# Loading the attention bias of one layer tile by tile instead of two heads at a time

## The diff under test

Each unit gets its own load, one head at a time, and its own place in the ring of 8,192 columns. `BIAS_IN_FLIGHT` goes from 8 pairs to 16 units, and `ROWS_FIRST` from 6 pairs to 12 units. A load waits for the last single unit whose columns it overwrites, and the add waits for its own unit's load. The bytes are the same; there are twice as many transfers for the bias. The ring still starts at column 0 with each turn of 32 units. By the new packing, units 27 to 31 of a turn take columns 0 to 2431; units 0 and 1 of the next turn (768 columns each) overwrite units 28 and 29 last, and unit 3 overwrites unit 31. In the packing before, pair 0 overwrites pair 12 (units 24 and 25) last, pair 1 overwrites pair 13, pair 3 pair 15.

```diff
--- before.py
+++ after.py
@@ -36,7 +36,7 @@
 WEIGHT_STEPS = ["norm_in", "norm", "folded", "k0n", "prod", "hi", "lo", "wx_zero"]
 
 
-HEAD_SLOTS, BIAS_IN_FLIGHT, ROWS_FIRST = 4, 8, 6
+HEAD_SLOTS, BIAS_IN_FLIGHT, ROWS_FIRST = 4, 16, 12
 ROW_SPACE = 8 * S
 
 
@@ -63,26 +63,26 @@
 
 def bias_places():
 
-    widths = [(TILES[k % NT] + 1) * P for k in range(2 * NT)]
+    widths = [(tile_of(u) + 1) * P for u in range(4 * NT)]
     places, at = [], 0
     for width in widths:
-        at = 0 if at + 2 * width > ROW_SPACE else at
+        at = 0 if at + width > ROW_SPACE else at
         places.append(at)
-        at += 2 * width
+        at += width
     last = []
-    for k, width in enumerate(widths):
-        before = [n for n in range(k - len(widths), k)
-                  if places[n] < places[k] + 2 * width and places[k] < places[n] + 2 * widths[n]]
-        last.append(max(before + [k - BIAS_IN_FLIGHT]))
+    for u, width in enumerate(widths):
+        before = [n for n in range(u - len(widths), u)
+                  if places[n] < places[u] + width and places[u] < places[n] + widths[n]]
+        last.append(max(before + [u - BIAS_IN_FLIGHT]))
     return places, last
 
 
 BIAS_AT, BIAS_AFTER = bias_places()
 
 
-def row_loads(k):
-
-    return 16 if TILES[k % NT] == 0 else 32
+def row_loads(n):
+
+    return 16 if tile_of(n) == 0 else 32
 
 
 SERIAL = count()
@@ -1244,7 +1244,7 @@
             def _(eng):
                 def first_bias():
                     for n in range(FIRST):
-                        load_bias(eng, t, bias, s["first"], n, n if bias is None else 0)
+                        load_bias(eng, t, bias, s["first"], n, n if bias is None else n % 2)
 
                 if bias is not None:
                     first_bias()
@@ -1635,18 +1635,17 @@
 
 def load_bias(eng, t, bias, sem, n, head):
 
+    one = bass.ds(head, 1)
     if bias is None:
-        one = bass.ds(head, 1)
         eng.dma_start(t["bias"][:, n * S:(n + 1) * S], t["bands"][one, :, :].rearrange("o p c -> p (o c)")).then_inc(sem, 16)
     else:
-        tile = TILES[n % NT]
+        tile = tile_of(n)
         width = (tile + 1) * P
-        both = bass.ds(head, 2)
-        to = t["bias"][:, BIAS_AT[n]:BIAS_AT[n] + 2 * width].rearrange("p (s c) -> p s c", c=width)
         if tile:
-            eng.dma_start(to[:, :, 0:width - P], bias[both, tile * P:(tile + 1) * P, 0:width - P].rearrange("s p c -> p s c")
-                          ).then_inc(sem, 16)
-        eng.dma_start(to[:, :, width - P:width], t["corners"][both, :, width - P:width].rearrange("s p c -> p s c")).then_inc(sem, 16)
+            eng.dma_start(t["bias"][:, BIAS_AT[n]:BIAS_AT[n] + width - P],
+                          bias[one, tile * P:(tile + 1) * P, 0:width - P].rearrange("o p c -> p (o c)")).then_inc(sem, 16)
+        eng.dma_start(t["bias"][:, BIAS_AT[n] + width - P:BIAS_AT[n] + width],
+                      t["corners"][one, :, width - P:width].rearrange("o p c -> p (o c)")).then_inc(sem, 16)
 
 
 def load_first_outputs(eng, t, c):
@@ -1677,7 +1676,7 @@
     EARLY, LATE = 5, 9 + LAG
     toeplitz = bias is None
     NBIAS = HEAD_SLOTS if toeplitz else BIAS_IN_FLIGHT
-    n_bias = HP * 2 if toeplitz else U // 2
+    n_bias = HP * 2 if toeplitz else U
 
     pieces, starts = [], []
     for u in range(U):
@@ -1685,7 +1684,7 @@
         starts.append(len(pieces))
         pieces += [(at, min(4, n - at)) for at in range(0, n, 4)]
     NPC = len(pieces)
-    assert NPC % 6 == 0 and n_bias % NBIAS == 0 and U % RING == 0 and NGRP % 2 == 0
+    assert NPC % 6 == 0 and U % NBIAS == 0 and U % RING == 0 and NGRP % 2 == 0
 
     def first(u):
         return u // U * NPC + starts[u % U]
@@ -1777,8 +1776,9 @@
                 def row_bias(place, ready, n):
                     if ready and n < ROWS_FIRST:
                         return
-                    place.wait(eng, "biased", 2 * BIAS_AFTER[n] + 2)
-                    load_bias(eng, t, bias, s[f"bias{n % NBIAS}"], n, place.turn * 2 * HP + 2 * unit(2 * n)[0])
+                    place.wait(eng, "biased", BIAS_AFTER[n] + 1)
+                    p, tile, side, width = unit(n)
+                    load_bias(eng, t, bias, s[f"bias{n % NBIAS}"], n, place.turn * 2 * HP + (2 * p + side))
 
                 def loads(place, ready):
                     if toeplitz:
@@ -1791,8 +1791,7 @@
                     for n in range(U):
                         if n % GU == 0:
                             queries(place, ready, n // GU)
-                        if n % 2 == 0:
-                            row_bias(place, ready, n // 2)
+                        row_bias(place, ready, n)
 
                 eng.wait_ge(t["q_stored"], t["q_stored_n"])
                 for g in range(2):
@@ -1900,10 +1899,10 @@
                     turn.wait(eng, "null_in", u // 2 + 1)
                     turn.wait(eng, "tr", first(u - RING + 1))
                     turn.wait(eng, "qk", u + 1)
-                    slot = (2 * p + side if toeplitz else u // 2) % NBIAS
-                    lo = (2 * p + side + 1) * S - width if toeplitz else BIAS_AT[u % U // 2] + side * width
+                    slot = (2 * p + side if toeplitz else u) % NBIAS
+                    lo = (2 * p + side + 1) * S - width if toeplitz else BIAS_AT[u % U]
                     if not toeplitz:
-                        turn.wait_loads(eng, f"bias{slot}", row_loads(u // 2) * n_bias // NBIAS, row_loads(u // 2) * (u // 2 // NBIAS + 1))
+                        turn.wait_loads(eng, f"bias{slot}", row_loads(u) * U // NBIAS, row_loads(u) * (u // NBIAS + 1))
                     elif (u // 2) % NT == 0:
                         turn.wait_loads(eng, f"bias{slot}", 16, 16 * (u // U + 1))
                     eng.tensor_tensor_reduce(
```

## The computation

```python
# layer 2, cut
xn = layernorm(x, g_in)
q = (xn @ Wq).reshape(b, n, H, DH).transpose(0, 2, 1, 3) * scale
k, v = split(xn @ Wkv)            # a null key and value are put ahead of them
sim = jnp.einsum('bhid,bjd->bhij', q, k)
sim = sim + concatenate([null_col, attn_bias], axis=-1)     # attn_bias: 16 x 1024 x 1024
sim = jnp.where(causal_mask, neg, sim)
sim = jnp.where(mask_p[:, None, None, :], sim, neg)
attn = jax.nn.softmax(sim, axis=-1)
out = jnp.einsum('bhij,bjd->bhid', attn, v)
x = x + layernorm(out.transpose(0, 2, 1, 3).reshape(b, n, INNER) @ Wo, g_out)
```

## Where the time went without the edit

| | before |
|---|---|
| median of 3 runs | 2135.28 us (2134.81 to 2137.88) |
| profiled execution | 2137.88 us, span 2136.1 us |
| TensorE busy | 1946.0 us, 91% of the span |
| VectorE busy | 1656.1 us, 78% |
| ScalarE busy | 1344.6 us, 63% |
| GpSimd busy | 1043.0 us, 49% |
| DMA | 339.35 MB, mean 159 GB/s |

### Profiler output for the unedited kernel

How to read it: one execution, slowest core, us unless ns; L and a number is a source line. 1 busy time by engine, 2 the same in 40 slices (tenths; PEclk the granted TensorE clock), 3 DMA queues, 4 the chain that set the end, 5 groups by cost and what they waited for, 6 DMA issues and landing times. The chain is left out here.

```text
span 2136.1 us, 39020 instructions
## 1 busy us (share of the span) xinstructions
PE 1946.0 (91%) x12122; PEld 1435.2 (67%) x12122; DVE 1656.1 (78%) x4090; ACT 1344.6 (63%) x2922; POOL 1043.0 (49%) x1310
## 2 busy tenths in 40 slices
PE   6998596999999998589999999985896999999988
PEld 5887474766666668466666666675664666666668
DVE  5777866888888876758888888858576888888857
ACT  2222675777777774247777777744585777777753
POOL 1443223666766652306666666613034666766633
PEclk9999697999999999899999999997897999999999
DMA  5640168333333343387889999840465433333333
GB/s 147 191 128 21 34 233 277 109 119 119 119 119 119 119 153 111 126 286 222 250 256 256 256 256 256 254 160 10 153 239 176 133 119 119 119 119 119 119 114 119
DMA packets 244232, 339.35 MB, mean 159 GB/s; under 512 B 24854, under 2 KB 150940, under 8 KB 244028
## 3 DMA queue, kind: packets, MB, share of 16 engines
q1 hardware_dynamic: 244028, 336.85, 51.0%
HBM read 250.62 MB, written 102.91 MB: 166 GB/s over the span
## 5 line engine op out<-in xcount | busy, mean ns | idle before, releaser
L1736 POOL TENSOR_SCALAR at_row<-at_row,at_inv 128x769 f32<-128x769 f32 (+7 forms) x384 | 695.7, 1812 | 405.7 <-DVE at_inv L1892 403.7
L1935 ACT ACTIVATE at_row<-at_row,at_nmax 128x769 f32<-128x769 f32 (+7 forms) x768 | 594.3, 774 | 208.6 <-DVE at_nmax L1909 201.5
L1909 DVE CUSTOM_DVE_ANT_0 at_row<-at_s,bias,at_row 128x768 f32<-128x768 f32 (+7 forms) x768 | 614.5, 810 | 44.1 <-PE at_s L1840 32.9
L1852 PE MATMUL at_t<-ident,at_row 128*128 128x128 f32 x3456 | 529.0, 280 | 2.0 <-ACT at_pt L1930 1.5
L1852 PEld LDWEIGHTS at_t<-ident,at_row 128*128 128x128 f32 x3456 | 389.3, 141 | 205.7 <-issue 111.3
L1839 PE MATMUL at_s<-k_hh,q_hl 128*128 128x512 f32 (+3 forms) x1152 | 460.7, 400 | 38.0 <-SPq L1800 33.6
L1867 PE MATMUL at_o<-at_pt,v 128*64 128x256 f32 (+3 forms) x2688 | 454.8, 454 | 1.7 <-DVE at_pt L1747 1.7
L1840 PE MATMUL at_s<-k_lp,q_h 65*128 65x512 f32 (+3 forms) x1152 | 392.9, 353 | 0.0
L1930 ACT ACTIVATE at_pt<-at_t 128x512 f32<-128x512 f32 (+2 forms) x576 | 308.5, 536 | 118.5 <-PE at_t L1852 115.7
L1747 DVE COPY at_pt<-at_t 128x384 f32<-128x384 f32 (+3 forms) x576 | 280.9, 488 | 116.4 <-PE at_t L1852 115.6
L1867 PEld LDWEIGHTS at_o<-at_pt,v 128*64 128x64 f32 x2688 | 160.7, 136 | 161.1 <-issue 96.2
(11 more groups left out here) (259 smaller groups left out, 2802.5 us busy)
## 6 DMA issues: line engine op xcount, KB each, us to landing
q_dram<-o_in SPq DMA_DIRECT2D x76, 512.0 KB, 4.4
bias<-bands_dram SPq DMA_DIRECT2D x64, 512.0 KB, 5.8
q_hl<-q_dram SPq DMA_DIRECT2D x96, 256.0 KB, 4.2
q_hl<-q_dram SPq DMA_DIRECT2D x192, 128.0 KB, 3.1
bands_dram<-brow_dram SPq DMA_DIRECT2D x2, 8192.0 KB, 32.5
bias<-corners_dram SPq DMA_DIRECT2D x128, 128.0 KB, 7.0
bias<-in_fside SPq DMA_DIRECT2D x16, 896.0 KB, 5.5
q_h<-q_dram SPq DMA_DIRECT2D x48, 256.0 KB, 4.8
```

Of the source, the lines that this page charges most:

```text
L1736: return eng.tensor_scalar(cells(u), cells(u), inv[:, u % RING:u % RING + 1], None, ALU.mult)
L1852: last = eng.transpose(t_ps[m % NTR][:, c * P:(c + 1) * P], weights(u)[:, here:here + P], t["ident"][:])
L1909: eng.tensor_tensor_reduce(out=weights(u), in0=s_ps[u % 2][:, 0:width], in1=bt[:, lo:lo + width], scale=-1.0, scalar=null_cell(u)[:, 0:1], ...
L1935: eng.activation(cells(u), cells(u), ACT.Exp, scale=-1.0, bias=nmax[:, i:i + 1], accum_out=rsum[:, i:i + 1]).then_inc(s["exp"], 1)
```

## Expected

The prediction took TensorE to set the pace in layer 2's attention. Its terms summed as 2135.3 - 0.5 + 1.5 = 2136.3 us; it predicted 2136.5 us, range 2132 to 2147 us.

## Measured

Slower: a run takes 0.52% more time than it did.

| | before | after |
|---|---|---|
| median | 2137.22 us (5 runs, 2134.81 to 2141.44) | 2148.65 us (5 runs, 2144.28 to 2151.23) |
| ratio | | 1.0052, 95% interval 1.0037 to 1.0068 |
| profiled execution, span | 2136.1 us | 2156.7 us |
| layer 2's attention, first bias add to the end of the last | 961.29 to 1388.73: 427.4 us | 965.56 to 1409.62: 444.1 us |
| span left behind it | 747.4 us | 747.1 us |

The changed kernel is 11.4 us slower. Its profiled execution (2158.51 us) is a long one of its kind, 9.9 us above the median; so the profile tells where the time went, and its 20.6 us of longer span are more than the typical loss. Of these, 16.6 us lie in layer 2's attention and 4.3 us ahead of it. All 22 executions of the changed kernel on record lie in two groups: 7 from 2144.0 to 2145.5 us and 15 from 2148.5 us up, none between.

The account below looks back on a forecast made before the run.

Parts of the forecast that it names:

- TensorE sets the pace, the DMA share of 0.91 costs nothing: Layer 2's attention: TensorE, busy 259.65 of 260 us, was said to bound it; DMA share 0.91 against layer 3's 0.37 costs nothing.
- What the change can give back is 0 to 1 us: Layer 2's attention: VectorE's waits on bias transfers, 4.3 + 0.2 us in 380 us, were counted as 0 to 1 us gain.
- Unit 0 may load after unit 28, 4 units ahead, and it just fits: Turn seam: lead falls from about 12 to 6.8 us; half a pair's load, estimated at 4 to 5 us, just fits.
- Elsewhere the lead grows: Bias loads away from the turn seam: more lead claimed, as the second 1024-column tile waits for unit 12 instead of 15.
- the sum: Whole kernel: 2135.3 - 0.5 + 1.5 = 2136.3 us, from which 2136.5 us was predicted.
- off the path as long as data land in time: Bias queue in the attention: about 30 more issues per turn were said to cost nothing if data land in time.
- The strongest way to slower: At 7 turn seams: corner blocks land some 2 us late each, 14 us in all, giving 2149 us; slower by over 0.2%: 0.28.
- 0 to 2 us for 11 more issues before the query stores: Ahead of the attention: 11 more load issues come before the first query stores, said to cost 0 to 2 us.
- 1.5 us for all that the change adds: Whole kernel: the forecast's one added cost, + 1.5 us, in its sum to 2136.3 us.

## Looking back

### Why the prediction was wrong

The forecast was no change, 2136.5 us with a range up to 2147. The measured median is 2148.65 us, 0.52% slower.

**The main cause.** A turn is 32 units, each one tile of one head, and the bias ring starts at column 0 again with every turn. The new packing puts the last units of a turn on these first columns, so that the first units of the next turn wait for them: unit 3 may load only once unit 31 has been added. The SP queue works in order, so the loads of units 3 to 7 (ten issues, 5.7 us), then six query loads and two output stores (5.6 us) all go out after that add, and the load of unit 8, the first 1024-column tile, comes last: 11.4 us after the add instead of 6.3 us in the kernel before, and 1.65 us before VectorE is free for it. VectorE then waits 1.8 to 4.1 us at each of the 7 seams (the places where one turn ends and the next begins), 21.1 us in all against 4.3 us before. With the ring restarted at 6912 columns instead of 8192, and not one transfer fewer, the kernel took 2137.95 us: 10.7 of the 11.4 us came back.

**"TensorE sets the pace, the DMA share of 0.91 costs nothing": right.** Before, TensorE was busy for 259.65 of 260 us. After, the mean DMA share is lower (0.83) and the stage slower; over the stage no bandwidth was missing. What has no slack is VectorE's lead on TensorE: the next logits need the buffer that the late add frees, and TensorE idled 10.2 us at that wait in 1010 to 1390 us, where it had 1.2.

**"What the change can give back is 0 to 1 us": about right, the true size up to 2.** With the restart at 6912 VectorE has at most 0.4 us of waits for the bias left, and the attention took 425.4 us against 427.4 before, in one profiled execution each.

**"Unit 0 may load after unit 28, 4 units ahead, and it just fits": right for units 0 to 7.** The leads of the first five shrank and no add waited for its bias: the 768- and 640-column tiles had 2.7 and 0.0 us of idle time in 380 us. At one seam of the changed kernel the load of unit 0 was issued at 1176.78 us and its add began at 1182.60 us, a lead of 5.8 us where 6.8 had been estimated. Over the stage one head's 320 KB landed in 3.6 us and its corner block in 5.0 us (medians), against the 4 to 5 us of the estimate.

**"Elsewhere the lead grows": this step failed, and with it the sum, which had no term for the end of a turn.** Leads were counted from the semaphore wait that a load has in the program to its use. Even by that count it was not so for units 1 to 4, which fell from 7 or 8 units to 4 or 5. By that count unit 8 was safe, since its own wait lies 16 units back and never binds. The lead that counts begins when the in-order queue reaches the load, and for unit 8, counted to the end of the add before it, it shrank from 6.75 to 1.65 us, as everything behind unit 3's wait was pushed back. Its corner block landed 3.1 us sooner than a pair's (4.7 against 7.8 us), and that made up for only a part of the 5.1 us; the wait at that seam grew by 2.0 us. The doubled issues were said to lie off the path as long as data land in time, in a queue that mostly waits for VectorE. That reading was wrong too: between 1110 and 1370 us the queue of the kernel before waited for VectorE 63.8 us and for TensorE 28.7 us, 36% of the time in all. At the end of a turn ten issues stand between unit 31's add and unit 8. The Trainium skill, page "DMA: Bandwidth & Descriptors", section "Anatomy of one DMA — SWDGE (gpsimd) path", says that a semaphore wait is taken by the issuing sequencer before dispatch, and not by the DMA engines; the trace agrees for the SP queue, with unit 8's transfer not issued before 1194.03 us although nothing of its own held it back. In the section "Issuing engines are not separate DMA queues" of that page the Trainium skill calls the time to initiate a DMA usually small beside the DMA. One is (0.43 to 0.49 us against 3.6 us); the ten in a row, with 5.6 us for the queries and stores, are not.

**The strongest way to slower: about the right size at the wrong tile.** The prediction named corner blocks of a turn's first unit that land 2 us late at each of 7 seams, 14 us, 2149 us. The loss does come once in each seam, and 11.4 us is near to it, but it comes at the ninth unit, through the queue's order and not through slow landing; that the sizes are alike is luck. Slower by over 0.2% was given 0.28, and the range ended 1.65 us below what came.

**"0 to 2 us for 11 more issues before the query stores": not settled.** The sum has 1.5 us for all that the change adds and does not say what beside these issues is in it. The first bias add came 4.3 us later in the changed kernel's profile, 2.3 us later with the ring restarted at 6912, 2.5 us later with it restarted at 6656 and 10 units loaded first, but only 0.2 us later where the pairs were loaded as two transfers each, with the same 22 issues. Each is one profiled execution, and the granted clock differs too: from 884 us to the first add it was 0.90 in the changed kernel, 0.94 before and 0.93 with the restart at 6912. The kernel with the restart at 6912 has those issues too and equals before within 0.1% (2 us), so the median holds no more of it than that, beside what its attention gives back.

**Are the transfers themselves the cost?** No: with the kernel before and only its loads split in two, 2139.24 us (1.0011, 1.0001 to 1.0021). The other way round, the kernel before with no load split but with the first pairs of a turn held until the last of the turn before, took 2153.68 us (1.0073). The late waits are enough, the count is not.

### What to carry to other kernels

In a prefetch ring served by an in-order queue, count each load's lead from the moment the queue can reach it: the last wait of any load ahead of it, plus the issue time of all that stands between, queries and stores too. Look for the place where the ring's period starts again; a greedy packing that fills the ring to its end leaves the tail of one period on the first places of the next, and using less of the ring (6912 of 8192 columns here) gave the first five units of a turn 8 or 9 units of lead instead of 4 or 5. Other units paid for it with shorter leads of their own, 8 to 13 units where it had been 12 to 16, and those were still enough. Then ask which tile behind that place is the largest: the wait shows there and not at the load that was held.

### What the runs showed of the hardware that was not expected

The clock of TensorE can fall behind such a wait. After the longest one of the changed kernel (VectorE waited 4.1 us, TensorE 2.52 us) the granted clock went to its half level, 1.2 GHz. In the two stretches of 2 us before it stood at that level TensorE was busy for 0.71 and 0.77 us:

```profile
1366.00:1368.00 2.00, 0.71 (x6) 0.47 (x4) 0.12 (x1) 0.00 (x0) 0.00 (x0) 1.00 1.02 341
1368.00:1370.00 2.00, 0.77 (x4) 0.65 (x6) 2.00 (x5) 0.79 (x1) 0.65 (x1) 0.73 0.79 253
1370.00:1372.00 2.00, 2.00 (x9) 0.86 (x10) 1.99 (x6) 1.39 (x4) 1.23 (x3) 0.50 1.08 268
1372.00:1374.00 2.00, 2.00 (x12) 2.00 (x11) 1.04 (x3) 1.78 (x5) 0.91 (x1) 0.50 1.01 240
1374.00:1376.00 2.00, 2.00 (x10) 1.30 (x10) 1.02 (x3) 1.09 (x3) 1.99 (x1) 0.57 1.05 366
```

The lost clock in these rows is at most 2 x (0.27 + 0.50 + 0.50 + 0.43) = 3.4 us of full speed, more than the 2.52 us that TensorE idled; the other six waits of that execution, 1.8 to 3.8 us, were followed by no stretch of 6 us below 1.00. The kernel with pair loads and late waits has the same once: after its longest wait at a seam, 4.5 us, the granted clock was 0.96 and 0.76 in the stretches of 6 us from 1254 and from 1260 us, and after no other seam below 1.00. It may be why this execution of the changed kernel is longer than most of its kind, and why its executions lie in two groups with 2.9 us of empty space between them, but neither was tested. The Trainium skill, page "TensorE: Matmul & The Clock Gate", Part 1, has the slow level as the default that activity lifts; the trace agrees, with 1.00 again in the stretch from 1376 us, TensorE having been busy throughout the three stretches before.

In these kernels the issue of a bias transfer of 128 partitions took a median of 0.43 us of the SP queue for one head, with 64 KB and with up to 448 KB, and of 0.47 us (input) and 0.49 us (corners) for two heads with 128 to 896 KB; single ones took up to 3 us. So the issue time went with the number of transfers and hardly with their size, and splitting each in two nearly doubled it.
